# A two-layer kernel on eight cores: block 1's reciprocal, its last gated unit, the last layer-norm rows and the slot fills change places

## The chip, the cores and the metric

The kernel runs on the 8 cores of one Trainium2 chip. Each core has five engines with queues of their own: TensorE (PE; its weight loads are listed as PEld), VectorE (DVE), ScalarE (ACT), GpSimd (POOL) and SyncE (SP), which here only issues DMAs. They meet through semaphores. The metric is the device time of the slowest core in microseconds (us). Two cores of different chunks do the same instructions on different rows; the batch has 2 sequences of 1024 tokens, four cores share a sequence, and every core computes all of layer 0 for its sequence and layer 1's queries for its own 256 tokens.

## What is computed

```python
xn = _layernorm(x)
x = x + _L0_attn_ref(xn, ...) + _L0_ffn_ref(xn, ...)
xn = _layernorm(x)
x = x + _L1_attn_ref(xn, ...) + _L1_ffn_ref(xn, ...)
# L0 attention: k = k / (gj_cumprod + 1e-08);  q = q / (p_cum + 1e-08);  k = k * p_exp;  softmax over 1024 keys, one head
# L0 feed-forward: h = silu(x @ w1) * (x @ w2);  gelu(h @ h1);  gelu(h @ h2);  h @ w3
# L1 attention: a convolution over tokens, 16 heads;  L1 ffn: 16-head attention, then 8 experts, two chosen per token
```

## The kernel before

**Layer 0** works in two blocks of 512 tokens (block 0 and block 1) and eight tiles of 128 tokens (rows qt 0 to 7 of the attention). The tables `BESIDE` and `TAIL` say which *units* of the feed-forward stand beside which attention row. A unit `("z", n, k)` is a gated unit of block n: two products on PE, a Silu on ACT, then on DVE the product of the two (`glu_done`). `("h1", n, k)` and `("h2", n, k)` are hidden products with a Gelu, `("y", n)` the last product, `m1` and `m2` the attention's own MLP. Units take turns in three banks of PSUM (banks 5 to 7), so a unit on PE waits until the unit that last used its bank has been read; `y` of block 0 waits for the DVE product of `z(1,0)`, and `z(1,2)` for that of `z(1,1)`.

For row qt, PE makes the scores (L923, L925), DVE finds the maximum (`peak`, L554), ACT the Exp (L1408), PE turns the probabilities (L935), ACT copies them (L1415) and PE forms the weighted sum (`weigh`, L945), which DVE keeps (L563). Block 1's gates are prepared on DVE beside rows 0 to 2: `weights`, `inverses` (whose last instruction is a reciprocal over 128x512, L511), `gate_queries`, `gate_keys`. ACT holds one table of functions at a time; a change from Exp to Silu or Gelu is an ACT_TABLE_LOAD (L1270).

**Between the layers** (`TAIL`, `keys_values`) PE finishes `m2` of block 1 (L816), DVE adds it to the tokens, takes the statistics of the four tiles (L379, L382), ACT the root, and DVE normalises them (L387) into `stage`. PE then picks the core's own 256 normalised rows by products with `picked_ident` (L986), ACT copies them, PE transposes the block (L795), and the own queries (L991) and the keys (L994) follow. The keys are split into three bf16 parts: ACT copies the first (`k_hi_kept`), DVE makes the two others (`split_rest`, L594 to L596). Between these steps DVE runs `convolve` (L603 to L607).

**The slots and the ring.** Layer 1 first fills twenty *slots* (`SLOTS`): a slot is three products on PE (six for a query slot), and one copy on ACT (two for a query slot). Then come the *ring* items: a *peak* is two products of 512 columns on PE (L1089) whose maximum DVE takes (L641), and eight peaks make one group, whose maxima POOL splits into bf16 parts (`split`, L1637 to L1641), PE turns (L1096), DVE copies (L648) and SP stores into the query slots. `RING_START` holds the first eleven peaks and the first turn, and `FILLS` says how many slot fills PE does after each. When all slots are kept, the main loop starts: 64 steps, each with two key-score products (L1111), one or two ring items, and the sums (L1125), while ACT takes the Exps (L1510). The convolution's keys, values and queries (L1042, L1054, L1064) stand beside steps 2 to 6. SP stores the convolution's keys and queries and loads them into the second set of slots (`store_conv`, `load_conv`), which the peaks of group 4 read.

The order on each engine is that of the code; nothing reorders it.

Of the kernel before, what the change touches and what calls it, by code (L numbers as in the profile page):

```python
# [24 lines left out]
P = 128  # L25
# [35 lines left out]
FIRST_PAIRS = 5  # L61


AHEAD = 11
FILLS = (1, 1, 1, 1, 1, 1, 1, 4, 1, 2, 1, 2)
# [13 lines left out]
def parts(kind, n, first=0, end=FC):  # L79
# [8 lines left out]
          ([("z", 1, 1), ("y", 0, 0)], parts("z", 1, 2, 4)), (parts("h1", 1, 0, 2), parts("h1", 1, 2, 3) + [("fold", 0, 0)]),  # L88
# [3 lines left out]
EARLY_BANKS, LATER_BANKS = range(2, 8), range(5, 8)  # L92


def unit_banks():
# [7 lines left out]
    later = [u for pair in BESIDE for units in pair for u in units] + [u for units in TAIL for u in units]  # L103
    fixed = {("qk", 0, 0), ("qk", 1, 0), ("turn", 0, 0)}
# [90 lines left out]
def build(nc, t, out):  # L195
    ctx = ExitStack()
    with ctx:
# [6 lines left out]
        def flat(a):  # L204
# [72 lines left out]
        picked_ident = sb("picked_ident", [P, CHUNKS * P])[:, :]  # L277
# [35 lines left out]
            "l_var l_rs l_n l_t_psum l_t_kept own_ready lk_ready lq_ready lv_ready k_hi_kept q_hi_kept k_parts_kept own_psum slots_ready slots_kept picked own_t_psum "  # L313
# [48 lines left out]
        def slot_bank(i):  # L362

            return (2, 3)[i % 2] if i < FIRST_SLOTS else (4, 7)[i % 2]
# [8 lines left out]
        def _(dve):  # L373
# [56 lines left out]
            def unit(kind, n, k=0):  # L430
# [36 lines left out]
                elif kind == "m2":  # L467

                    dve.wait_ge(S["m2_ready"], n + 1)
                    v.tensor_tensor(x_tok[:, blk(n)], x_tok[:, blk(n)], ps[:, bank, :], ALU.add).then_inc(S["m2_kept"], 1)  # L470
                    dve.wait_ge(S["m2_kept"], n + 1)
                    stats(n, x_of[n], "l_var")
                    if n == 0:
                        layer1_norm(0)

            def layer1_norm(s):
                if s == 0:
                    dve.wait_ge(S["glu_done"], 2 * FC)
                    normalise(s, x_of[s], lambda j: stage[:, s, tile(j)], "l_rs", s + 1, "l_n")
                else:  # L480
                    first_norm(s, x_of[s], lambda j: stage[:, s, tile(j)], 5, "l_n")
# [22 lines left out]
            def inverses(b):  # L504
# [5 lines left out]
                link(v.tensor_tensor(inverse[b], zc[:, blk(b)], offset[b], ALU.mult))  # L510
                link(v.reciprocal(inverse[b], inverse[b]))  # L511
# [33 lines left out]
            inverses(0)  # L545
# [27 lines left out]
            beside = {0: (rope, decay), 1: (weights, inverses), 2: (gate_queries, gate_keys), 3: (lambda n: add_biases(0),),  # L573
                      4: (add_biases,)}
# [42 lines left out]
            split_rest(0, 0, "k_hi_kept", ps[:, 1, :], k_parts, blk(0), "k_parts_kept")  # L617
            convolve(0)
            split_rest(0, 0, "q_hi_kept", ps[:, 0, OWN:2 * OWN], q_parts, slice(0, OWN), "q_parts_kept")
            split_rest(1, 1, "k_hi_kept", ps[:, 1, :], k_parts, blk(1), "k_parts_kept")  # L620
            convolve(1)
            def add_bias():

                dve.wait_ge(S["own_t_psum"], 1)
                v.tensor_tensor(tiled(xb_own), tiled(ps[:, 6, 0:OWN]), rep("bo", OT), ALU.add).then_inc(S["xb_ready"], 1)
# [98 lines left out]
            def expert_bias():  # L724
# [5 lines left out]
            beside = {9: (add_bias,),  # L730
                      36: (lambda: heads_out(0),), 45: (expert_norm,), 47: (expert_normed,), 49: (keep_out1,),
# [11 lines left out]
            for item in RING_START:  # L743
                ring_work(*item)
# [45 lines left out]
        def _(pe):  # L790
# [21 lines left out]
            def last(bank, src, weights, ready):  # L812

                for j in range(BT):
                    for fc in range(FC):
# [1009 lines left out]
```

## Time and profile before

| what | us |
|---|---|
| median of 3 runs | 316.78 (316.49 to 317.01) |
| profiled execution, its own time | 316.8 |
| its span (slowest of the 8 cores, core 2) | 315.0 |
| spans of cores 0 to 7 | 312.9, 313.1, 315.0, 312.8, 313.2, 312.9, 314.9, 313.0 |
| busy on core 2: PE, DVE, ACT, POOL | 289.0, 193.0, 198.4, 50.1 |
| chain that ended last, shares | PE 71%, DVE 13%, ACT 9%, issue 3%, DMA 2% |

The times of the trace count from the span's start. In a row of the *timeline*, the columns are the start, the time from the first start to the last end of the merged instructions, the engine, the line, the operation, what it writes and reads, their shape and count, and in brackets the idle time of the engine just before and what ended it. In a row of the *windows* they are the stretch, its length, then the busy time (with the count of instructions) of PE, PEld, DVE, ACT and POOL, the clock granted to PE (1.00 is 2.4 GHz), the DMA engines' share and GB/s. Core 2 is read unless core 0 is named.

### The profile page before, as it was taken

What the parts mean: (1) busy time and instruction counts of PE and PEld (TensorE: products, weight loads), DVE (VectorE), ACT (ScalarE), POOL (GpSimd) and SP (SyncE); (2) the same over time, 40 slices, a digit from 0 to 9 for tenths busy, and PEclk for the clock granted to TensorE, in tenths of its full rate; (3) what the DMA queues carried; (4) which work ended last, traced back from release to release, by engine and by line L of the source; (5) the groups of instructions that cost most, each with busy time, mean ns of one, the idle gap of its engine ahead of it and who ended that gap; (6) DMA issues with size and microseconds to landing.
All of it is one profiled execution on the core that took longest, in us unless ns stands there. A gap on an engine that the chain in (4) does not pass through costs nothing.

```text
span 315.0 us, 4777 instructions; the slowest of 8 cores (312.8 to 315.0 us)
## 1 busy us (share of the span) xinstructions
PE 289.0 (92%) x1754; PEld 163.9 (52%) x1768; DVE 193.0 (61%) x358; ACT 198.4 (63%) x366; POOL 50.1 (16%) x87
## 2 busy tenths in 40 slices
PE   7999989968999997998889799999999898989993
PEld 2555534535554555866534345543434444448993
DVE  4868994996407110445977485688888994514214
ACT  2579866754634727344467766667778889885452
POOL 0092050030005004210422610101101102000000
PEclk9999999999999999999979999999999999999998
DMA  6985010000003000062000081100100000000000
GB/s 138 321 274 128 2 62 37 0 2 0 0 0 102 0 0 1 2 205 63 1 1 0 1 256 49 19 11 4 22 5 2 2 1 3 0 2 0 3 0 17
DMA packets 11367, 13.67 MB, mean 43 GB/s; under 512 B 5192, under 2 KB 8272, under 8 KB 10960
## 3 DMA queue, kind: packets, MB, share of 16 engines
q1 hardware_dynamic: 11344, 13.37, 15.0%
q8 instruction: 14, 0.23, 0.3%
q14 instruction: 9, 0.07, 0.1%
HBM read 12.86 MB, written 0.46 MB: 42 GB/s over the span
## 4 chain that ended last, share of the span: by engine, by line
PE 71%; DVE 13%; ACT 9%; issue 3%; DMA 2%; SPq 0%; ACTq 0%; DVEq 0%
PE ps L809 14%; PE ps L1089 7%; PE ps L1111 6%; PE ps L1125 6%; ACT qk L1510 6%; PE ps L1194 5%; PE ps L816 5%; PE ps L1244 4%; PE ps L802 4%; PE ps L1015 3%; DVE neg_m L641 3%; PE ps L945 2%; PE ps L881 2%; PE ps L923 2%; DMA cst<-in_consts 2%
## 5 line engine op out<-in xcount | busy, mean ns | idle before, releaser
L641 DVE TENSOR_REDUCE neg_m<-ps 128x1 f32<-128x1024 f32 x64 | 75.9, 1221 | 19.6 <-PE ps L1089 19.4
L1510 ACT ACTIVATE qk<-ps 128x512 f32<-128x512 f32 (+1 forms) x128 | 73.1, 600 | 17.5 <-PE ps L1111 17.0
L809 PE MATMUL ps<-we,wf 128*128 128x512 f32 x128 | 57.6, 595 | 1.2 <-ACT we L1304 1.2
L809 PEld LDWEIGHTS ps<-we,wf 128*128 128x128 f32 x128 | 23.3, 190 | 26.6 <-issue 25.8
L1270 ACT ACT_TABLE_LOAD x23 | 29.5, 1283 | 1.1 <-PEq L1818 0.7
L1111 PE MATMUL ps<-qslot,kslot 128*128 128x256 bf16 x128 | 24.4, 275 | 1.3 <-issue 1.3
L1111 PE MATMUL ps<-qk,kslot 128*128 128x256 bf16 x128 | 23.0, 275 | 0.4
L1111 PEld LDWEIGHTS ps<-qslot,kslot 128*128 128x128 bf16 x128 | 10.2, 97 | 20.4 <-ACT qk L1510 8.4
L1125 PE MATMUL ps<-qk,wf 128*32 128x256 f32 x256 | 20.5, 391 | 0.0
L1546 ACT ACTIVATE qk<-ps,cols 128x256 f32<-128x256 f32 x32 | 12.9, 474 | 11.7 <-PE ps L1194 11.7
L1089 PE MATMUL ps<-kslot,qk 128*128 128x512 bf16 x58 | 17.8, 380 | 1.7 <-DVE neg_m L641 1.1
L1089 PE MATMUL ps<-kslot,qslot 128*128 128x512 bf16 x57 | 18.0, 392 | 1.4 <-ACT kslot L1458 0.9
L802 PE MATMUL ps<-big,wf 128*128 128x512 f32 x32 | 15.3, 604 | 2.6 <-issue 2.6
L1194 PE MATMUL ps<-stage_t,we 128*128 128x256 f32 x64 | 16.4, 389 | 0.0
L554 DVE TENSOR_REDUCE nm<-ps 128x1 f32<-128x128 f32 (+7 forms) x8 | 6.1, 759 | 16.6 <-PE ps L925 16.5
L765 DVE SCALAR_TENSOR_TENSOR stage<-ps,gates,stage 128x128 f32<-128x128 f32 x14 | 4.3, 347 | 19.0 <-PE ps L1244 19.0
L1244 PEld LDWEIGHTS ps<-we,qk 128*128 128x128 f32 x128 | 15.3, 192 | 0.3
L1244 PE MATMUL ps<-we,qk 128*128 128x128 f32 x128 | 15.4, 275 | 0.0
L1015 PE MATMUL ps<-big,we 128*128 128x512 bf16 x47 | 13.8, 408 | 1.5 <-DVE big L596 1.0
L1111 PEld LDWEIGHTS ps<-qk,kslot 128*128 128x128 bf16 x128 | 9.7, 98 | 10.6 <-ACT qk L1510 5.1
L1637 POOL CAST m_split<-neg_m 128x8 bf16<-128x8 f32 x8 | 1.5, 191 | 85.3 <-DVE neg_m L641 85.3
L1458 ACT ACTIVATE kslot<-ps,cst 128x512 bf16<-128x512 f32 x16 | 11.0, 688 | 5.4 <-PE ps L1015 5.2
(235 smaller groups left out, 457.8 us busy)
## 6 DMA issues: line engine op xcount, KB each, us to landing
we<-in_L_ffn_We SPq DMA_DIRECT2D x2, 1024.0 KB, 7.2
wf<-in_wf SPq DMA_DIRECT2D x1, 1280.0 KB, 17.6
rot<-in_rot SPq DMA_DIRECT2D x1, 1024.0 KB, 12.8
wf<-in_wf SPq DMA_DIRECT2D x1, 1024.0 KB, 15.5
w<-in_w SPq DMA_DIRECT2D x1, 960.0 KB, 10.1
we<-in_sel_k SPq DMA_DIRECT2D x1, 768.0 KB, 5.3
we<-in_sel_q SPq DMA_DIRECT2D x1, 768.0 KB, 5.1
w<-in_w SPq DMA_DIRECT2D x1, 580.0 KB, 12.3
```

The costliest lines, as they stand in the source:

```text
L641: v.tensor_reduce(neg_m[:, g % 2, at:at + 1], pair, AX.X, ALU.max, negate=True).then_inc(S["ring_free"], 1)
L802: ins = mm(ps[:, b, :], wf[:, WF[w] + fc * P:WF[w] + (fc + 1) * P], xn_t[:, blk(n)], start=True, stop=True)
L809: ins = mm(ps[:, bank, :], wf[:, at:at + P], src[:, blk(fc)], start=fc == 0, stop=fc == FC - 1)
L816: ins = mm(ps[:, bank, tile(j)], src[:, fc * BLK + j * P:fc * BLK + (j + 1) * P], weights[:, fc * D:(fc + 1) * D], start=fc == 0, stop=fc ...
L1015: ins = mm(ps[:, bank, :], sel_k[:, at:at + P], k_parts[:, part, blk(s)], start=part == 0, stop=part == PARTS - 1)
L1089: ins = mm(ps[:, bank + f, :], qslot[a][:, own_slot(h), tile(qt)], kslot[a][:, h // 2, blk(f)], start=True, stop=True)
L1111: ins = mm(ps[:, score_bank(n), pair * OWN:(pair + 1) * OWN], kslot[a][:, h // 2, tile(s)], qslot[a][:, own_slot(h), :], start=True, stop= ...
L1125: ins = mm(ps[VW * i:VW * (i + 1), 7, 0:OWN], va[a][:, s, GH * (g % GROUPS) + i, :], probs_of(a, step, (i % 2) * 2 * OWN + (i // 2) * OWN, ...
L1194: ins = mm(ps[:, 2 * (e % 2) + half, m * OWN:(m + 1) * OWN], we1[:, at:at + P], o1_t, start=True, stop=True)
L1244: ins = mm(ps[:, bank, tile(j)], qk[:, e % 2, fc * OWN + j * P:fc * OWN + (j + 1) * P], we2[:, at:at + D], start=fc == 0, stop=fc == FC - 1)
L1270: nc.scalar.add_instruction(mybir.InstLoadActFuncSet(name=nc.get_next_instruction_name(), act_func_set_id=TABLES[name], ins=[], outs=[]))
L1510: fn(probs_of(a, step, par * 2 * OWN, 2 * OWN), ps[:, score_bank(n), :], ACT.Exp, scale=HEAD_SCALE[a]).then_inc(S["probs_done"], 1)
```

## The change

In layer 0, `inverses` is cut in two: the product stays beside row 1, the reciprocal (`invert`) goes behind the maximum of row 3 and the keeping of row 1. `z(1,3)` leaves its place and stands behind the weighted sum of row 2 (`BEHIND`). On ACT the Silu of `z(1,1)` stands ahead of the Exp of row 3. `h1(1,0)` and `h1(1,1)` go behind the transposes of row 3.

VectorE, from block 1's offsets to the first key gate, before:

```order
L507 TENSOR_SCALAR big<-big 128x512
L510 TENSOR_TENSOR big<-big 128x512
L511 RECIPROCAL big<-big 128x512
L452 SCALAR_TENSOR_TENSOR we<-ps,cols,stage 128x512
L559 RECIPROCAL sm<-sm 128x1
L554 TENSOR_REDUCE nm<-ps 128x1
L563 SCALAR_TENSOR_TENSOR big<-ps,sm,big 128x128
L452 SCALAR_TENSOR_TENSOR we<-ps,cols,stage 128x512
L457 TENSOR_TENSOR rot<-ps,rows 128x512
```

Here the wide reciprocal (L511) stands ahead of both gatings (`we<-ps,cols,stage`: first `z(1,0)`, then `z(1,1)`) and of the maximum of row 3 (`nm`). The same place on VectorE after:

```order
L531 TENSOR_SCALAR big<-big 128x512
L534 TENSOR_TENSOR big<-big 128x512
L459 SCALAR_TENSOR_TENSOR we<-ps,cols,stage 128x512
L586 RECIPROCAL sm<-sm 128x1
L581 TENSOR_REDUCE nm<-ps 128x1
L590 SCALAR_TENSOR_TENSOR big<-ps,sm,big 128x128
L537 RECIPROCAL big<-big 128x512
L459 SCALAR_TENSOR_TENSOR we<-ps,cols,stage 128x512
L464 TENSOR_TENSOR rot<-ps,rows 128x512
```

The wide reciprocal moved behind four instructions, one of them the gating of `z(1,0)`.

Between the layers, `m2` of block 1 is added and measured row by row from two banks (`last_rows`), block 0's transposes go ahead of it, block 1's transposes start tile by tile, and the own queries come from the transposed block by four products with picked weights (`own_wq`, made on POOL); `picked_ident`, the own-row products and their copy go. The own rows for the residual (`xb_own`) are now summed on POOL from `stage`. `convolve(0)` goes behind the splits, `convolve(1)` behind the first eight maxima.

TensorE, from the last `m1` products of block 1 to the first slot fill, before:

```order
L881 MATMUL ps<-stage_t,w 128x512 x4
L816 MATMUL ps<-w,qk 128x128 x16
L795 MATMUL ps<-cst,stage 128x128 x4
L978 MATMUL ps<-big,w 128x512
L998 MATMUL ps<-w,big 128x128 x4
L986 MATMUL ps<-picked_ident,stage 128x128 x8
L795 MATMUL ps<-cst,stage 128x128 x4
L991 MATMUL ps<-big,w 128x256
L994 MATMUL ps<-big,w 128x512
L1015 MATMUL ps<-big,we 128x512 x3
```

L816 is `m2` of block 1, L986 the picking of own rows, L991 the query product, L1015 the first slot. The same place on TensorE after:

```order
L911 MATMUL ps<-stage_t,w 128x512 x4
L1007 MATMUL ps<-cst,stage 128x128 x4
L845 MATMUL ps<-w,qk 128x128 x16
L1015 MATMUL ps<-big,w 128x512
L1031 MATMUL ps<-w,big 128x128 x4
L1007 MATMUL ps<-cst,stage 128x128 x4
L1023 MATMUL ps<-big,own_wq 128x256 x4
L1027 MATMUL ps<-big,w 128x512
L1048 MATMUL ps<-big,we 128x512 x3
```

Block 0's four transposes moved ahead of `m2` of block 1 (the sixteen 128x128 products), the eight own-row products are gone, and the query product has become four.

The last five slots (`RING_FILLS`) are filled beside steps 0 to 4 of the main loop, through bank 6; the convolution's steps move from 2 to 6 to 5 to 9. VectorE between the splits and the first turned maxima, after (before, lines 603 to 607 stood once between the splits and once ahead of all the maxima):

```order
L634 TENSOR_SCALAR big<-big,cols 128x512
L636 SCALAR_TENSOR_TENSOR big<-big,cols 128x511
L638 SCALAR_TENSOR_TENSOR big<-big,cols 128x511
L667 TENSOR_REDUCE neg_m<-ps 128x1 x8
L634 TENSOR_SCALAR big<-big,cols 128x512
L636 SCALAR_TENSOR_TENSOR big<-big,cols 128x512
L638 SCALAR_TENSOR_TENSOR big<-big,cols 128x512
L674 COPY m_t<-ps 24x128
```

The second `convolve` now stands where POOL splits the same eight maxima. POOL's two memsets and both sums of own rows stand behind the splits of groups 0 and 1. SP loads the first experts' weights and stores the convolution behind the turn of group 1, and starts `load_conv(0)` only behind the turn of group 2.

```diff
+RING_FILLS = 5
-FILLS = (1, 1, 1, 1, 1, 1, 1, 4, 1, 2, 1, 2)
+FILLS = (1, 1, 1, 1, 1, 1, 1, 3, 0, 1, 1, 0)
+UNFILLED = len(SLOTS) - RING_FILLS
-          ([("z", 1, 1), ("y", 0, 0)], parts("z", 1, 2, 4)), (parts("h1", 1, 0, 2), parts("h1", 1, 2, 3) + [("fold", 0, 0)]),
+          ([("z", 1, 1), ("y", 0, 0)], parts("z", 1, 2, 3)), ([], parts("h1", 1, 0, 3) + [("fold", 0, 0)]),
+BEHIND = ("z", 1, 3)
...
+            return (2, 3)[i % 2] if i < FIRST_SLOTS else (4, 7)[i % 2] if i < UNFILLED else 6
...
+            def last_rows(bank):
+                for j in range(BT):
+                    row = x_of[1](j)
+                    dve.wait_ge(S["m2_ready"], 2 + j)
+                    v.tensor_tensor(row, row, ps[:, 3 if j % 2 else bank, tile(j)], ALU.add).then_inc(S["m2_kept"], 1)
+                    dve.wait_ge(S["m2_kept"], 2 + j)
+                    link(v.bn_stats(st[:, 1, j, :], row))
+                    ins = v.bn_aggr(mv[:, 1, j, :], st[:, 1, j, :])
...
+                if qt == 2:
+                    invert(1)
                 units(*BESIDE[qt][0])
...
+                if qt == 2:
+                    unit(*BEHIND)
...
-            convolve(0)
             split_rest(0, 0, "q_hi_kept", ps[:, 0, OWN:2 * OWN], q_parts, slice(0, OWN), "q_parts_kept")
-            split_rest(1, 1, "k_hi_kept", ps[:, 1, :], k_parts, blk(1), "k_parts_kept")
-            convolve(1)
+            split_rest(1, 0, "k_hi_kept", ps[:, 1, :], k_parts, blk(1), "k_parts_kept")
+            convolve(0)
...
             for item in RING_START:
+                if item == ("turn", 0):
+                    convolve(1)
                 ring_work(*item)
...
+                    pe.wait_ge(S["m2_kept"], 1 + BT)
+                    normed_turned(1)
+                    pe.wait_ge(S["picked"], 2 * CHUNKS)
                     pe.wait_ge(S["l_t_kept"], 2)
+                    for c in range(CHUNKS):
+                        ins = mm(ps[:, 0, OWN:2 * OWN], own_wq[:, tile(c)], x3_t[:, c * OWN:(c + 1) * OWN], start=c == 0,
+                                 stop=c == CHUNKS - 1)
...
+            steps = (*((n, lambda n=n: fill_slots(UNFILLED + n, UNFILLED + n + 1)) for n in range(RING_FILLS)),
+                     (5, lambda: conv_keys(0)), (6, lambda: conv_keys(1)), (7, lambda: conv_values(0)),
+                     (8, lambda: conv_values(1)), (9, conv_queries), (36, lambda: gather(0)), (39, lambda: project(0, "o", "wo_ready")),
...
+                if g == 0:
+                    act.wait_ge(S["xb_ready"], 1)
...
                 if n == 0:
-                    own_rows()
+                    clear_values()
+                    pool.wait_ge(S["l_n"], 1 + BT)
+                    link(own_rows(xb_own, flat(stage)))
...
-                if g == 0:
+                if g == 1:
                     sp.wait_ge(S["slots_kept"], len(SLOTS))
                     load_first_layers(0)
                     load_second_layers(half)
-                if g == 1:
                     store_conv()
+                elif g == 2:
                     load_conv(0)
-                elif g == 2:
                     load_conv(1)
```

## Rows read from the trace of the kernel before

**Rows 1.** Windows, core 0, four us at the start of the ring.

```profile
160.00:164.00 4.00, 4.00 (x20) 1.82 (x19) 4.00 (x4) 3.19 (x5) 0.00 (x0) 1.00 0.00 0
```

**Rows 2.** Windows, core 2, the same stretch.

```profile
160.00:164.00 4.00, 4.00 (x13) 1.50 (x12) 2.50 (x3) 2.29 (x3) 0.00 (x0) 0.61 0.00 0
```

**Rows 3.** Timeline, DVE: reciprocal of block 1, gating of z(1,0), keeping of row 1.

```profile
65.29 3.35 DVE L511 RECIPROCAL big<-big 128x512 f32<-128x512 f32 x1
68.68 0.75 DVE L452 SCALAR_TENSOR_TENSOR we<-ps,cols,stage 128x512 f32<-128x512 f32 x1
...
70.14 0.34 DVE L563 SCALAR_TENSOR_TENSOR big<-ps,sm,big 128x128 f32<-128x128 f32 x1
```

**Rows 4.** Timeline, PE: z(1,1), y of block 0, z(1,2), z(1,3), h1(1,0) and h1(1,1).

```profile
65.88 1.96 PE L802 MATMUL ps<-big,wf 128*128 128x512 f32 x4 [1.44 <-issue]
69.49 3.84 PE L816 MATMUL ps<-wf,we 128*128 128x128 f32 x32 [1.66 <-DVE we L452]
...
74.00 1.95 PE L802 MATMUL ps<-big,wf 128*128 128x512 f32 x4 [0.35 <-issue]
76.78 1.95 PE L802 MATMUL ps<-big,wf 128*128 128x512 f32 x4 [0.82 <-issue]
...
80.39 7.11 PE L809 MATMUL ps<-we,wf 128*128 128x512 f32 x16
```

**Rows 5.** Timeline, PE: m2 of block 1, own rows, keys of block 1, convolution's queries.

```profile
141.89 3.81 PE L816 MATMUL ps<-w,qk 128*128 128x128 f32 x32 [0.87 <-ACT qk L1318]
...
149.54 2.02 PE L986 MATMUL ps<-picked_ident,stage 128*128 128x128 f32 x16 [0.70 <-issue]
...
152.69 1.12 PE L994 MATMUL ps<-big,w 128*128 128x512 f32 x2
...
196.58 1.99 PE L1064 MATMUL ps<-big,rot 128*128 128x256 f32 x8
```

**Rows 6.** Timeline, DVE: normalising of blocks 0 and 1, statistics, key split, convolution.

```profile
141.26 1.11 DVE L387 TENSOR_SCALAR stage<-big,mv,rs 128x128 f32<-128x128 f32 x4 [1.56 <-POOL rs L1579]
...
146.46 0.87 DVE L379 BATCH_NORM_STATS2 st<-big 128x6 f32<-128x128 f32 x4
...
148.32 1.11 DVE L387 TENSOR_SCALAR stage<-big,mv,rs 128x128 f32<-128x128 f32 x4
...
155.78 0.68 DVE L594 TENSOR_TENSOR stage<-ps,big 128x512 f32<-128x512 f32 x1
...
158.08 0.75 DVE L605 SCALAR_TENSOR_TENSOR big<-big,cols 128x512 f32<-128x512 f32 x1
```

**Rows 7.** Timeline, PE of core 0: first two peaks, first key scores.

```profile
159.11 0.59 PE L1089 MATMUL ps<-kslot,qslot 128*128 128x512 bf16 x2 [0.87 <-ACT kslot L1458]
...
160.19 0.59 PE L1089 MATMUL ps<-kslot,qslot 128*128 128x512 bf16 x2
...
177.71 0.60 PE L1111 MATMUL ps<-qslot,kslot 128*128 128x256 bf16 x4 [1.33 <-issue]
```

**Rows 8.** Timeline, DVE of core 0: the first eight maxima.

```profile
159.74 9.14 DVE L641 TENSOR_REDUCE neg_m<-ps 128x1 f32<-128x1024 f32 x8 [0.48 <-PE ps L1089]
```

**Rows 9.** Timeline, POOL of core 0: the last of the five instructions of split(0).

```profile
170.03 0.19 POOL L1641 CAST m_split<-m_rest 128x8 bf16<-128x8 f32 x1
```

**Rows 10.** Timeline, ACT of core 0: the last query slot's two copies.

```profile
176.41 1.19 ACT L1464 ACTIVATE qslot<-ps 48x512 bf16<-48x512 f32 x2
```

**Rows 11.** Timeline, DVE: an addition of two tensors in SBUF.

```profile
96.88 0.66 DVE L465 TENSOR_TENSOR big<-big 128x512 f32<-128x512 f32 x1
```

**Rows 12.** Timeline, POOL: one small instruction beside that addition, and alone.

```profile
97.05 0.58 POOL L1578 TENSOR_SCALAR sd<-mv 128x4 f32<-128x4 f32 x1 [30.67 <-DVE mv L382]
...
139.79 0.24 POOL L1578 TENSOR_SCALAR sd<-mv 128x4 f32<-128x4 f32 x1 [8.73 <-DVE mv L382]
```

**Rows 13.** Windows: the last stretch in which the DMAs of load_conv(1) move bytes.

```profile
212.70:212.90 0.20, 1.00 0.39 61
```

**Rows 14.** Timeline, PE: the first peak of group 4.

```profile
214.03 0.59 PE L1089 MATMUL ps<-kslot,qk 128*128 128x512 bf16 x2
```

More of the change, by code:

```diff
@@ L480, in layer1_norm @@
                 else:
-                    first_norm(s, x_of[s], lambda j: stage[:, s, tile(j)], 5, "l_n")
+                    dve.wait_ge(S["sd_ready"], 5)
+                    link(v.reciprocal(rs[:, s, :], sd[:, s, :]))
+                    for j in range(BT):
+                        v.tensor_scalar(stage[:, s, tile(j)], x_of[s](j), mv[:, s, j, 0:1], rs[:, s, j:j + 1], ALU.subtract,
+                                        ALU.mult).then_inc(S["l_n"], 1)
             ones = one_col[:, 0:1].to_broadcast([P, BLK])
@@ L810, in hidden, with last @@
                 ins.then_inc(S[ready], 1)
-            def last(bank, src, weights, ready):
+            def last(bank, src, weights, ready, other=None):
                 for j in range(BT):
+                    if other and j >= 2:
+                        pe.wait_ge(S["m2_kept"], j)
                     for fc in range(FC):
-                        ins = mm(ps[:, bank, tile(j)], src[:, fc * BLK + j * P:fc * BLK + (j + 1) * P],
+                        ins = mm(ps[:, other if other and j % 2 else bank, tile(j)], src[:, fc * BLK + j * P:fc * BLK + (j + 1) * P],
                                  weights[:, fc * D:(fc + 1) * D], start=fc == 0, stop=fc == FC - 1)
-                ins.then_inc(S[ready], 1)
+                    if other or j == BT - 1:
+                        ins.then_inc(S[ready], 1)
             def unit(kind, n, k=0):
@@ L958, in _ @@
                 weigh(qt)
+                if qt == 2:
+                    unit(*BEHIND)
             scores(KT - 1)
@@ L967, in _, with normed_turned @@
             weigh(KT - 1)
+            def normed_turned(s):
+                for j in range(BT):
+                    pe.wait_ge(S["l_n"], s + 1 + (j if s else 0))
+                    ins = nc.tensor.transpose(ps[:, (0, 7)[s], tile(j)], stage[:, s, tile(j)], ident)
+                ins.then_inc(S["l_t_psum"], 1)
             def keys_values(s):
                 pe.wait_ge(landed["w1"], 16)
-                pe.wait_ge(S["l_n"], s + 1)
-                if s:
-                    pe.wait_ge(S["m2_kept"], BLOCKS)
                 if s == 0:
-                    turn(0, lambda j: stage[:, 0, tile(j)]).then_inc(S["l_t_psum"], 1)
                     pe.wait_ge(S["l_t_kept"], 1)
@@ L980, in keys_values @@
                 else:
[L982 to L991 removed]
+                    pe.wait_ge(S["m2_kept"], 1 + BT)
+                    normed_turned(1)
+                    pe.wait_ge(S["picked"], 2 * CHUNKS)
                     pe.wait_ge(S["l_t_kept"], 2)
+                    for c in range(CHUNKS):
+                        ins = mm(ps[:, 0, OWN:2 * OWN], own_wq[:, tile(c)], x3_t[:, c * OWN:(c + 1) * OWN], start=c == 0,
+                                 stop=c == CHUNKS - 1)
+                    ins.then_inc(S["lq_ready"], 1)
                     pe.wait_ge(S["k_parts_kept"], 1)
@@ L1025, in fill_slots @@
                     ins.then_inc(S["slots_ready"], 1)
-            for units in TAIL:
-                for u in units:
-                    unit(*u)
+            for u in [*TAIL[0], *TAIL[1]]:
+                unit(*u)
+            normed_turned(0)
+            for u in TAIL[2]:
+                unit(*u)
             keys_values(0)
@@ L1422, in _ @@
                     units(BESIDE[qt][0][:1])
+                if qt == 2:
+                    units(BESIDE[qt][0][:1])
                 exps_0(qt + 1)
-                if qt != 1:
+                if qt not in (1, 2):
                     units(BESIDE[qt][0])
@@ L1566, in _ @@
             g.tensor_copy(mask_b[:, :], cst[:, CST["mask"]:CST["mask"] + P]).then_inc(S["consts"], 1)
-            for c in range(CHUNKS):
-                g.tensor_scalar(picked_ident[:, tile(c)], ident, pick(c), None, ALU.mult).then_inc(S["picked"], 1)
             words = lambda slot: slot.rearrange("p u t -> p (u t)").bitcast(F32)
@@ L1604, in _ @@
                     S["picked"], 1)
+            for c in range(CHUNKS):
+                g.tensor_scalar(own_wq[:, tile(c)], wcol("q"), pick(c), None, ALU.mult).then_inc(S["picked"], 1)
             pool.wait_ge(S["h2_ready"], BLOCKS * FC)
```

101 lines of the change are left out of this document (47 added, 54 removed).

## The prediction

> **What bounds the kernel now.** The page's chain of waits comes first: TensorE carries 71% of it, so time is won where TensorE waits or where something is made shorter on the engine that it waits for. Three such places lie in the reach of this change. At 65 to 74 us VectorE is late: the wide reciprocal of 3.35 us stands ahead of the gating of z(1,0) [rows 3], and y of block 0 waits 1.66 us for that gating, then z(1,2) 0.35 and z(1,3) 0.82 us [rows 4]. At 142 to 159 us, between the layers, a chain through all engines ends in the split of block 1's keys on VectorE, which starts at 155.78 [rows 6]. And from the first peak to the first key scores TensorE feeds slots and peaks for 18.60 us (159.11 to 177.71 on core 0), the last 1.33 of them waiting for the last slot's copies [rows 7]. The windows of two cores show a fourth thing: on core 2 the clock granted to TensorE falls to 0.61 on average at 160 to 164 us, while core 0 keeps 1.00 there [rows 1, 2]. Cores 2 and 6 end at 315.0 and 314.9, the other six between 312.8 and 313.2 (the table of spans). So the fall costs the slowest core 1.9 us.
>
> **The change part by part.**
>
> *Layer 0, the reciprocal.* In the new order VectorE reaches the gating of z(1,0) when its Silu is done. The products of z(1,1) wait for the same Silu and start at 65.88 [rows 4], so the gating starts at about 65.8. The gating, the small reciprocal, the maximum and the keeping take from 68.68 to 70.48 now [rows 3], 1.8 us, and end at 67.6; the wide reciprocal ends at 71.0, the gating of z(1,1) at 71.7. TensorE finishes z(1,1)'s products at 67.84, does y at once instead of at 69.49, and is through y and the transposes at about 71.7, in time for z(1,2) at 71.9. That is 2.1 us ahead of 74.00 [rows 4]. From there to h1(1,0) TensorE takes 6.39 us now, 0.82 of them in the wait for the Silu of z(1,2) [rows 4]. The weighted sum of row 2, moved ahead of z(1,3), fills most of that wait; I take 0.7. Sum: **-2.8 us** (bounds: 2.1 if the sum doesn't fit in, 2.9 if it fills all). The reciprocal itself is hidden behind y; if y's cover were gone it would cost its 3.35 again. What follows, h1 and h2 with scores between, is TensorE's own work, so the gain is carried on. The Silu ahead of the Exp of row 3 costs nothing: the Exp is needed only by transposes that stand behind y. The two h1 units that now stand behind the transposes of row 3 are the same work in another order.
>
> *Between the layers.* Block 0's normalised rows are ready at 142.37 [rows 6]; their transposes now stand ahead of m2 of block 1, which starts at about 142.85 and not at 141.89 [rows 5]: a loss of 0.95. It ends at 146.5 rather than 145.7. Behind it come 2.62 us to the start of block 1's normalising at 148.32 [rows 6], mostly an addition, statistics (0.87 for four tiles [rows 6]), their aggregation and a root. Only the last tile's share is still behind m2. I take off 1.3, half of it (bounds: 0.65, the statistics alone, and 1.9). So block 1 is normalised at 148.9 where it was at 149.43. But the picking of own rows, 2.02 us on TensorE [rows 5], no longer stands ahead of block 1's transposes, and these run tile by tile; the block is transposed and copied at 149.7. The four-part query product takes its place: 1.99, the price of the convolution's queries, which have the same shape [rows 5]. Keys of block 1 start at 151.7, where they started at 152.69. The product (1.12 with its tail [rows 5]) and ScalarE's copy, about half a us, lead to the split. Today VectorE is late there, since convolve(0) and the query split stand in between; with convolve(0) behind the splits it starts at once, at 153.35 and not at 155.78: **-2.4 us** (bounds: -1.0, what the keys gain, and -3.2). The first peak comes as much earlier.
>
> *The start of the ring.* Counted from the first peak, VectorE's first eight maxima end at 9.77 on core 0 (159.74 plus 9.14, less 159.11 [rows 7, 8]), and POOL's five instructions end 1.34 us behind them, at 170.22 [rows 9]. Now convolve(1) starts on VectorE at that very moment: one scaling and two additions of 0.75 each [rows 6]. Whether the two engines shut each other out is the unknown of this sum. The nearest row: a small POOL instruction took 0.58 us while VectorE added two tensors from SBUF (96.88 to 97.54), ending just behind it, against 0.24 us alone [rows 11, 12]. Each of VectorE's three instructions would so hold up one of POOL's; I take 1.35 us, near the whole of convolve(1) (bounds: 0 and 2). POOL is then done at 12.5. TensorE turns the maxima, and does two pairs of peak and slot at 1.08 us each [rows 7]; the last slot is a query slot, whose two copies take 1.19 [rows 10]. Key scores start at 16.15, where they started at 18.60: -2.45. Five slots now stand in the main loop, where TensorE is the busy engine: three of a pair's five products each, 0.65, so +3.25 in all. ScalarE's copy of each hides behind the next step's products. Sum: **+0.8 us** (bounds: -0.6 and +1.4). Two transposes and an addition that leave step 9 are not counted.
>
> *Moved, costed at nothing.* POOL's value memset and own rows come behind split(0), and ScalarE's first keeping of sums (step 7) now waits for them. Behind that wait stand all Exps, so a late POOL would stop the loop; but POOL is through these some ten steps' work before, and between splits it idles. The convolution runs three steps later, and load_conv(0) now starts behind the turn of group 2, as load_conv(1) does today. Those DMAs end at 212.90, and the first peak of group 4 comes at 214.03 [rows 13, 14]: 1.1 us to spare, by the same steps.
>
> *The clock.* With less waiting ahead of the ring I take it that no core's clock falls to 1.2 GHz there: **-1.9 us** on the slowest core (bounds: 0 and -1.9).
>
> Sum against the profiled execution, 316.8 with its span of 315.0 and 1.8 around it, which is the median too: -2.8 -2.4 +0.8 -1.9 = -6.3, so **310.5 us**.
>
> **The rivals.**
>
> *POOL and VectorE don't disturb each other* at convolve(1): the ring starts 1.35 us earlier, 309.1. For it speaks that the row shows another kind of VectorE instruction; against it, that all three read SBUF as that addition does. The Trainium skill, page "SBUF — State Buffer", section "Who interferes with whom", says that a VectorE instruction with two SBUF inputs, or in a two-port mode, and a GpSimd instruction that reads SBUF exclude each other for the whole instruction. By that rule the time is 310.5; read as holding for the plain addition of the row alone, it is 309.1. The row agrees with it (0.58 against 0.24); no row here shows it for a scaling or for three instructions in turn.
>
> *The clock still falls on one core.* New waits of TensorE stand at 141 us (1.4, for block 0's rows) and ahead of the first turn (2.0, if POOL is late). If they bring the fall on any core, its 1.9 comes back: 312.4. For it: two of eight cores have it now at the end of such a stretch. Against: six don't, and the wait ahead of the ring gets shorter. The Trainium skill, page "TensorE: Matmul & The Clock Gate", section "What's actually happening", says that activity releases the throttle; by that any new idle stretch can bring it.
>
> *The change does not do what it says in layer 0*: the gating of z(1,0) still waits, for its Silu or for POOL's product of the same time, and TensorE starts y no earlier; then the 2.8 is not had, 313.3. Against it: the products of z(1,1) at 65.88 prove the Silu done.
>
> *Slower than before: the convolution's slots come too late.* SP's queue now holds the expert weights, the stores, the turn of group 2 and then load_conv(0). If the loads land more than 1.1 us late, the first peak of group 4 stands, and with it TensorE, us for us. It eats the whole gain from 7.4 us of delay on; ten us would give 319.4. Against it: the weights are loaded some ten steps ahead.
>
> **How the numbers follow.** Forecast 0.50; no disturbance 0.15; the clock 0.22; layer 0 without gain 0.08; the loads 0.03; the last 0.02 for no change by other causes. A range from 308.8 to 312.7 holds the first three with most of their bounds, about 0.82. What a measurement of this kernel can tell from no change is some 0.2%, 0.6 us. Faster by more: 0.95; within it 0.02; slower 0.03.
>
> **What would show it.** Right: y of block 0 begins on TensorE at 67.9 with no wait, h1(1,0) at about 77.6; the wide reciprocal begins at 67.6; the key split of block 1 begins 5.2 us earlier than 155.78; split(0) on POOL takes about 2.7 us and the first key scores come 16 us behind the first peak; no window below 1.00 on PEclk between 140 and 180. Wrong: a wait of TensorE on the convolution's loads at the first peak of group 4, a wait of ScalarE for the own rows at step 7, or fills in the main loop that wait for ScalarE's copies.

## The result, and the profile after

| | before | after |
|---|---|---|
| time, median of 4 runs (us) | 316.83 (316.49 to 317.01) | 313.59 (313.28 to 313.88) |
| ratio | | 0.9896, 95% interval 0.9880 to 0.9913 |
| profiled execution and its span | 316.8 and 315.0 (core 2) | 313.28 and 311.5 (core 6) |

The gain is 3.2 us, half of the 6.3 forecast; the time lies above the range. All times here and below are medians of the runs in which no die's clock was lower throughout (one run each of e5 and e7 and two of e9 are left out for it). The table of spans of after shows two kinds of cores:

```profile
core 0: 310.6 us, clock 0.992
core 1: 309.8 us, clock 0.999
core 2: 311.4 us, clock 0.990
core 3: 310.9 us, clock 0.990
core 4: 309.3 us, clock 0.997
core 5: 309.7 us, clock 0.999
core 6: 311.5 us, clock 0.995
core 7: 309.6 us, clock 0.996
```

Cores 0, 2, 3 and 6 are the four on which the clock granted to TensorE falls in 168 to 172 us, to 0.57 to 0.61 in the mean of that window; it was cores 2 and 6, at 158 to 164 us, before ([rows 2] is core 2). The level that it falls to is 1.2 GHz: on cores 0 and 2 the window from 170 to 172 us shows 0.50. In after, every core keeps 1.00 from 136 to 166 us, so the old fall is gone and this is a new one. The windows of core 6 (columns as in [rows 1]):

```profile
164.00:168.00 4.00, 1.98 (x9) 0.49 (x7) 3.22 (x5) 2.54 (x4) 2.26 (x6) 1.00 0.00 0
168.00:172.00 4.00, 4.00 (x15) 1.83 (x16) 2.21 (x3) 0.69 (x1) 4.00 (x2) 0.57 0.01 2
172.00:176.00 4.00, 3.06 (x24) 1.34 (x23) 3.17 (x4) 3.11 (x6) 3.63 (x5) 1.00 0.00 0
```

The same window of core 7, whose clock does not fall:

```profile
168.00:172.00 4.00, 3.10 (x20) 1.79 (x19) 3.48 (x3) 2.43 (x5) 3.90 (x3) 1.00 0.02 6
```

TensorE's timeline of core 6 shows what stands just ahead: a wait of 1.86 us for POOL's `split(0)`, then the turn (L1132), and behind it a peak and a slot at half speed (three slot products in 1.49 us, where two slots ahead of the wait do six in 1.53). The key scores are L1147 (they answer to [rows 7]):

```profile
164.54 1.53 PE L1048 MATMUL ps<-big,we 128*128 128x512 bf16 x6 [0.16 <-ACT qslot L1498]
167.93 0.23 PE L1132 MATMUL ps<-ident_b,m_split 128*24 128x128 bf16 x1 [1.86 <-POOL m_split L1678]
168.09 0.97 PE L1125 MATMUL ps<-kslot,qslot 128*128 128x512 bf16 x2
168.85 1.49 PE L1048 MATMUL ps<-big,we 128*128 128x512 bf16 x3
...
173.44 0.60 PE L1147 MATMUL ps<-qslot,kslot 128*128 128x256 bf16 x4 [0.90 <-issue]
```

And POOL's timeline of core 6, the five instructions of `split(0)`, 0.19 to 0.21 us each before (the last of them is in [rows 9]):

```profile
165.39 0.37 POOL L1674 CAST m_split<-neg_m 128x8 bf16<-128x8 f32 x1 [26.38 <-DVE neg_m L667]
165.85 0.72 POOL L1675 TENSOR_TENSOR m_rest<-neg_m,m_split 128x8 f32<-128x8 f32 x1
166.63 0.71 POOL L1676 CAST m_split<-m_rest 128x8 bf16<-128x8 f32 x1
167.42 0.20 POOL L1677 TENSOR_TENSOR m_rest<-m_rest,m_split 128x8 f32<-128x8 f32 x1
167.69 0.19 POOL L1678 CAST m_split<-m_rest 128x8 bf16<-128x8 f32 x1
```

VectorE runs `convolve(1)` from 165.24 to 167.29, and POOL's first three instructions each end 0.04 to 0.07 us behind one of its three.

Cut at five instructions of TensorE, the slowest core of before against the slowest of after, each stretch a difference of starts in the timelines:

| stretch | before, core 2 | after, core 6 | change | forecast |
|---|---|---|---|---|
| start to the products of z(1,1) | 65.88 | 66.22 | +0.34 | 0 |
| to m2 of block 0 | 67.96 | 65.49 | -2.47 | -2.8 |
| to the first peak | 25.63 | 23.78 | -1.85 | -2.4 |
| to the first key scores | 20.30 | 17.95 | -2.35 | -4.35 (-2.45 ring, -1.9 clock) |
| to the first peak of group 4 | 34.26 | 37.30 | +3.04 | +3.25 |
| to the end | 100.97 | 100.76 | -0.21 | 0 |
| span | 315.0 | 311.5 | -3.5 | -6.3 |

Where the clock doesn't fall, the fourth stretch is 18.60 before and 16.28 after: -2.32.

### The profile page after: what moved, and what is told of

Read it like the earlier page. It is cut to its first block, busy times and chain, and to the rows that moved or that the text cites. A ratio compares the mean times of both kernels' runs of the same rounds, so it can differ in the third digit from the quotient of the medians.

```text
span 311.5 us, 4761 instructions; the slowest of 8 cores (309.3 to 311.5 us)
## 1 busy us (share of the span) xinstructions
PE 286.4 (92%) x1742; PEld 163.4 (52%) x1756; DVE 192.7 (62%) x360; ACT 196.7 (63%) x365; POOL 57.3 (18%) x95
## 4 chain that ended last, share of the span: by engine, by line
PE 74%; DVE 11%; ACT 8%; issue 4%; DMA 1%; POOL 1%; ACTq 0%; DVEq 0%; POOLq 0%
PE ps L836 17%; PE ps L1125 7%; PE ps L1147 6%; PE ps L1160 6%; DVE neg_m L667 5%; ACT qk L1542 5%; PE ps L1224 5%; PE ps L829 5%; PE ps L845 5%; PE ps L1274 4%; PE ps L977 3%; PE ps L955 2%; PE ps L881 2%; PE ps L1048 2%; DMA big<-in_L_attn_x 1%
## 5 line engine op out<-in xcount | busy, mean ns | idle before, releaser
L1147 PE MATMUL ps<-qslot,kslot 128*128 128x256 bf16 x128 | 24.4, 275 | 0.9 <-issue 0.9
L1147 PE MATMUL ps<-qk,kslot 128*128 128x256 bf16 x128 | 23.0, 275 | 0.4
L1147 PEld LDWEIGHTS ps<-qslot,kslot 128*128 128x128 bf16 x128 | 10.6, 98 | 19.5 <-ACT qk L1542 7.0
L1125 PE MATMUL ps<-kslot,qslot 128*128 128x512 bf16 x60 | 18.9, 395 | 1.5 <-ACT kslot L1492 0.9
L1147 PEld LDWEIGHTS ps<-qk,kslot 128*128 128x128 bf16 x128 | 9.7, 98 | 10.5 <-ACT qk L1542 5.1
L1048 PE MATMUL ps<-big,we 128*128 128x512 bf16 x45 | 12.9, 397 | 1.1 <-DVE big L627 0.6
```

Of the source, the lines that this page charges most:

```text
L1048: ins = mm(ps[:, bank, :], sel_k[:, at:at + P], k_parts[:, part, blk(s)], start=part == 0, stop=part == PARTS - 1)
L1125: ins = mm(ps[:, bank + f, :], qslot[a][:, own_slot(h), tile(qt)], kslot[a][:, h // 2, blk(f)], start=True, stop=True)
L1147: ins = mm(ps[:, score_bank(n), pair * OWN:(pair + 1) * OWN], kslot[a][:, h // 2, tile(s)], qslot[a][:, own_slot(h), :], start=True, stop= ...
```

## The experiments

All are edits of the changed kernel, three rounds each. "Falls" counts the cores whose clock falls behind the turn in the profiled execution (in the last few us of the span it falls on every core of every run, before and after alike); "key scores" is their distance from the first peak on cores without a fall, "wait" that of TensorE for POOL ahead of the turn. The ratio compares runs on one chip and is to be preferred to a difference of times.

| run | time (us) | ratio to before (95%) | spans | wait ahead of the turn | key scores | falls |
|---|---|---|---|---|---|---|
| after | 313.59 | 0.9896 (0.9880 to 0.9913) | 309.3 to 311.5 | 1.86 | 16.28 | 4 |
| e1 | 311.04 | 0.9817 (0.9802 to 0.9832) | 308.2 to 309.3 | 0.65 | 15.06 | 0 |
| e2 | 312.27 | 0.9854 (0.9839 to 0.9868) | 308.9 to 310.3 | 0.57 | 16.28 | 0 |
| e3 | 311.21 | 0.9822 (0.9807 to 0.9836) | 308.1 to 309.4 | 0.26 | 15.82 | 0 |
| e4 | 312.41 | 0.9868 (0.9847 to 0.9890) | 308.7 to 310.4 | 1.86 | 16.28 | 1 |
| e5 | 314.68 | 0.9942 (0.9925 to 0.9959) | 311.0 to 312.9 | 1.86 | 16.28 | 5 |
| e6 | 313.03 | 0.9898 (0.9865 to 0.9931) | 310.0 to 311.2 | 0.97 | 19.69 | 0 |
| e7 | 312.87 | 0.9895 (0.9853 to 0.9938) | 309.4 to 311.6 | 1.86 | 16.28 | 6 |
| e8 | 309.20 | 0.9779 (0.9739 to 0.9819) | 306.5 to 307.4 | none | 14.86 | 0 |
| e9 | 314.03 | 0.9919 (0.9900 to 0.9938) | 309.5 to 312.3 | 2.34 | 16.36 | 5 |

**e1: `convolve(1)` away from `split(0)`.**

```diff
             for item in RING_START:
-                if item == ("turn", 0):
-                    convolve(1)
                 ring_work(*item)
...
-            beside = {36: (lambda: heads_out(0),), 45: (expert_norm,), 47: (expert_normed,), 49: (keep_out1,),
+            beside = {2: (lambda: convolve(1, (0,)),), 4: (lambda: convolve(1, (1, 2)),), 36: (lambda: heads_out(0),),
+                      45: (expert_norm,), 47: (expert_normed,), 49: (keep_out1,),
```

> convolve(1) leaves the place beside split(0) and stands beside steps 2 and 4 of the main loop. Theory: its three instructions on VectorE hold up POOL's split, and the wait of TensorE ahead of the first turn (1.86 us) that follows from it brings the fall of the clock on cores 0, 2, 3 and 6. Then split(0) takes 1.3 us and not 2.5, the wait shrinks to about 0.6, the first key scores come about 15.1 us behind the first peak where an undisturbed core needs 16.3 now, no core's clock falls; undisturbed spans go from 309.7 to 308.5, the slowest core from 311.5 to about 308.7, the time from 313.6 to about 310.7. Rival, the falls come from the waits between the layers (140 to 155 us) and not from this one: the turn is 1.2 us earlier, but some cores still fall and the time is about 312.4. Rival, no lock between the two engines: split(0) stays at 2.5 us and nothing changes.

POOL's timeline of core 6 in this run:

```profile
165.35 0.19 POOL L1675 CAST m_split<-neg_m 128x8 bf16<-128x8 f32 x1 [26.39 <-DVE neg_m L670]
165.62 0.21 POOL L1676 TENSOR_TENSOR m_rest<-neg_m,m_split 128x8 f32<-128x8 f32 x1
165.89 0.19 POOL L1677 CAST m_split<-m_rest 128x8 bf16<-128x8 f32 x1
...
166.43 0.19 POOL L1679 CAST m_split<-m_rest 128x8 bf16<-128x8 f32 x1
```

`split(0)` takes 1.27 us instead of 2.49, turn and key scores come 1.22 earlier, no clock falls. The loop gives 0.3 back, as `convolve(1)` now stands there. So the lock (VectorE's instructions hold up POOL's) is shown, and with the wait the fall has gone too; whether by the wait or by the lock itself is for e2 and e9.

**e2: the wait stays on POOL's side, TensorE is kept busy in it.**

```diff
                 filled += FILLS[i]
+                if i == 2 * GH - 1:
+                    for part in range(2 * PARTS):
+                        mm(ps[:, 6, :], sel_k[:, part * P:(part + 1) * P], k_parts[:, 0, blk(0)], start=True, stop=True)
```

> Six more products of 512 columns (bank 6, read by nobody) behind the last slot ahead of the first turn, about 1.3 us of work in the wait of 1.86; convolve(1) and POOL stay as they are. Theory, this wait of TensorE brings the fall: the turn stays 12.4 us behind the first peak, no core shows a granted clock below 1.00 at 164 to 176, all spans lie at 309 to 310, the time goes from 313.6 to about 311.8. Rival, the falls come from the waits between the layers or from elsewhere: some cores still fall, the slowest span stays at 311.5, the time at 313.6.

TensorE's timeline of core 6 (L1242 are the added products):

```profile
165.01 1.46 PE L1242 MATMUL ps<-big,we 128*128 128x512 bf16 x6
167.04 0.23 PE L1132 MATMUL ps<-ident_b,m_split 128*24 128x128 bf16 x1 [0.57 <-POOL m_split L1681]
167.20 0.61 PE L1125 MATMUL ps<-kslot,qslot 128*128 128x512 bf16 x2
167.64 0.81 PE L1048 MATMUL ps<-big,we 128*128 128x512 bf16 x3
```

The turn stands where it was, 12.45 us behind the first peak, and POOL is as late; yet every window of all cores from 136 to 184 us has PEclk 1.00, and six products that nobody reads make the kernel 1.3 us faster. The expected 311.8 was missed by 0.5: I had not counted that z(1,1), before any of this, begins between 65.3 and 66.2 us on the cores of one execution, and the odd cores have something of their own (e7).

**e9: the wait without the lock.** As e1, and two of the three fills go behind the turn:

```diff
-FILLS = (1, 1, 1, 1, 1, 1, 1, 3, 0, 1, 1, 0)
+FILLS = (1, 1, 1, 1, 1, 1, 1, 1, 2, 1, 1, 0)
```

> As the run in which convolve(1) stands in the main loop (POOL undisturbed, no fall on any core), but two of the three fills behind the eighth peak go behind the turn, so that TensorE again has nothing to do ahead of the turn, for about 1.9 us, with no lock on POOL. Theory, the wait itself brings the fall, whoever causes it: the turn stays at 11.2 us behind the first peak, on some three to five of the eight cores the granted clock falls right behind it and the key scores come 1.1 to 1.7 us later than on the others; slowest span 1.0 (the fills behind the turn) plus up to 1.7 above the 309.3 of that run, time about 313. Rival, the fall came from POOL and VectorE working side by side: no core falls, spans about 309.5 to 310.3, time about 312.

TensorE's timeline of core 2:

```profile
166.15 0.23 PE L1133 MATMUL ps<-ident_b,m_split 128*24 128x128 bf16 x1 [2.34 <-POOL m_split L1679]
166.30 2.68 PE L1049 MATMUL ps<-big,we 128*128 128x512 bf16 x6
168.78 1.06 PE L1126 MATMUL ps<-kslot,qslot 128*128 128x512 bf16 x2
```

and its windows:

```profile
164.00:166.00 2.00, 0.00 (x0) 0.00 (x0) 0.76 (x1) 0.62 (x1) 0.89 (x5) 1.00 0.00 0
166.00:168.00 2.00, 1.85 (x6) 0.73 (x7) 0.21 (x1) 0.26 (x1) 1.94 (x2) 0.60 0.00 0
168.00:170.00 2.00, 2.00 (x7) 0.74 (x6) 0.12 (x1) 1.12 (x2) 2.00 (x2) 0.55 0.01 3
```

POOL is undisturbed (the turn comes at 11.24), the wait is longer, and five cores fall, with key scores at 17.83 to 18.04 instead of 16.36. The time is 1.0 above the 313 expected, as the slowest core is an odd one (e7) with a fall. Here it is the standstill of TensorE that brings the fall, whoever causes it.

**e3: two slots back into the wait.**

```diff
-RING_FILLS = 5
-FILLS = (1, 1, 1, 1, 1, 1, 1, 3, 0, 1, 1, 0)
+RING_FILLS = 3
+FILLS = (1, 1, 1, 1, 1, 1, 1, 5, 0, 1, 1, 0)
```

> Two of the five slots that stand in the main loop go back ahead of the first turn, into the same wait (RING_FILLS 3, five fills behind the eighth peak). Theory: they cost nothing there and 0.67 us each in the main loop, so undisturbed spans go from 309.7 to about 308.3, and with the wait filled no core's clock falls: the time from 313.6 to about 310.2. Rival, the falls have another origin: about 312.2. Rival, ScalarE's copies of the added slots hold up the last query slot, and the key scores come later by what the loop gains: undisturbed spans stay at 309.7.

No fall. From the first peak to the first peak of group 4 core 4 takes 52.40 us instead of 53.36: 0.96 won of the 1.34 expected for two slots, and the time is 311.21 for 310.2. Of the 0.96, 0.44 lie ahead of the key scores (they wait 0.46 us for the store of the turned maxima, where they waited 0.90 for the last query slot's copies) and 0.52 behind them: out of the loop, a slot gave 0.26 us and not 0.67.

**e6: all five slots back.** `RING_FILLS = 0`, and `FILLS` as before the change.

> All five slots go back from the main loop to the ring start (RING_FILLS 0, the fills as before the change). By the prediction's own working a slot costs its 0.65 us on TensorE in either place, so the move gains only what waits it takes away. Theory: the main loop up to group 4 loses 3.0 to 3.3 us, the key scores start about 2.6 us later, undisturbed spans are 0.4 to 0.7 shorter (309.2 on the late cores); the fourth fill ahead of the turn leaves about 1.2 of the 1.86 us of wait. If that is short enough that no clock falls, the time is about 312; if some cores still fall, about 313.2. Rival, the fills are worth the move by themselves: undisturbed spans 0.5 or more longer, 313.5 to 314.5.

No clock falls, with a wait of 0.97. My theory of the size missed: the key scores come 3.4 us later, not 2.6 (7.23 behind the turn, as before the change), the rest of the core's time is 2.3 shorter (core 4: 135.67 against 137.99), so a core without a fall loses 1.1. That is what the rival said of the spans; the time is level with after by the ratio, as the falls are gone. With `convolve(1)` where it is, the move of the slots into the loop is thus worth 1.1 us. Move, `convolve(1)` and whatever else changed there, from the first peak to the end and without a fall, cost 0.4 us on core 4 (154.27 against 153.84) and 1.0 on core 5 (154.89 against 153.86): the prediction's +0.8 lies between.

**e4: block 0's transposes behind m2 of block 1.**

```diff
-            normed_turned(0)
             for u in TAIL[2]:
                 unit(*u)
+            normed_turned(0)
```

> The transposes of block 0 go back behind m2 of block 1. By the prediction's term (their wait costs 0.95 us ahead of m2) the first peak comes about 1 us earlier and the time falls by about 1. Theory now: the wait comes back behind m2, as the copy of the transposed block (0.7 us) ahead of the keys of block 0, and block 1's transposes then stand behind the values of block 0; the first peak moves by less than 0.3 us and the time stays within 0.5 of 313.6. Should the wait at 140 us be what brings the later fall of the clock, the falls go: about 312.

m2 of block 1 comes 1.07 us earlier and the first peak only 0.20: the wait went to the keys of block 0 (0.78, for the copy of the transposed block). By the ratio the time is 0.9 us below after. Only core 1 fell in the profiled execution, with the same wait of 1.86 with which 15 of 24 cores fell in after, e5 and e7; runs of 312.14 to 313.34 us fit a fall that comes and goes. Whether this edit makes falls rarer, and so whether the waits at 140 us have a share in them, stays open.

**e5: the reciprocal back beside row 1.** `invert` behind `inverse_products` beside row 1, the orders of TensorE and ScalarE as changed.

> Only the wide reciprocal of block 1 goes back beside row 1; the orders of TensorE and ScalarE stay as changed. By the prediction, the reciprocal is 2.1 of the 2.8 us of layer 0, the weighted sum ahead of z(1,3) the rest: y of block 0 waits again about 1.7 us for the gating, z(1,1) to m2 of block 0 takes about 67.4 us instead of 65.49, all spans are about 1.9 longer, the time about 315.4. Rival: the reciprocal is worth less than 1 us, since the gating of z(1,0) waits for its Silu or for POOL anyway, and the order of TensorE brought the gain: 314.4 or less.

z(1,1) to m2 of block 0 takes 67.03 us instead of 65.49 (expected 67.4): the reciprocal is worth 1.54, and the orders of TensorE and ScalarE, which stay changed here, the other 0.93 of 2.47. TensorE's timeline of core 6 shows y's old wait back (against none in after), and z(1,2) following without one:

```profile
69.83 3.84 PE L843 MATMUL ps<-wf,we 128*128 128x128 f32 x32 [1.66 <-DVE we L459]
73.50 0.49 PE L965 MATMUL ps<-cst,qk 128*128 128x128 f32 x3
73.83 1.88 PE L827 MATMUL ps<-big,wf 128*128 128x512 f32 x4
```

**e7: `load_conv(0)` back behind the turn of group 1.** It moves from the branch of group 2 to that of group 1, behind `store_conv()`.

> load_conv(0) goes back behind the turn of group 1 on SP's queue; nothing else changes. Theory: in the changed kernel cores 1, 3, 5 and 7 wait at the first peak of group 4 for these loads (0.43 us and what the standstill costs around it), and the stretch from the first key scores to that peak is 37.6 us there against 37.1 on cores 2 and 4: now all cores take 37.1 to 37.3, the odd cores' undisturbed spans are 0.5 shorter; the time, set by a core whose clock fell, moves by 0 to -0.4 from 313.6. Rival: the loads wait for the conv steps, which stand three steps later, not for the turn of group 2: the odd cores still take 37.6.

The odd cores take 37.26 us from the key scores to the first peak of group 4, 37.6 in after, against 37.1 to 37.3 on the even ones: these loads were 0.4 of the difference. The time cannot tell it, since it is set by the cores that fell, and six did.

**e8: four edits together.** `convolve(1)` in pieces behind the eleven peaks and beside steps 2 and 4, four fills behind the eighth peak with `RING_FILLS = 4`, e4 with block 1's transposes ahead of block 0's values, and e7.

> Four things at once: convolve(1) in three pieces behind the eleven peaks and beside steps 2 and 4; four fills behind the eighth peak, RING_FILLS 4; load_conv(0) back behind the turn of group 1; and block 0's transposes behind m2 of block 1, with block 1's own right behind the keys of block 0 and ahead of its values. Theory: m2(0) to the first peak takes 22.9 us instead of 23.78, the turn comes 11.3 us behind it with less than 0.3 us of wait, the key scores 14.7 behind it, the stretch to group 4 is 36.5 to 36.8; no clock falls; spans of 306.3 to 307.3, the time about 309. Rival, gains overlap (the pieces of convolve(1) and the maxima crowd VectorE in the first steps, so that what is won ahead of the loop is lost in it): spans of 308, the time 310.3.

309.20 us; by the ratios 7.0 us below the kernel before and 3.7 below the changed one; spans within 0.9 us of each other and no fall. The first peak is 22.83 behind m2 of block 0, the key scores 14.86 behind it. The next stretch is less good than expected: 37.0 to 37.2 us to group 4, not 36.5 to 36.8; the pieces of `convolve(1)` in the loop (+0.3 in e1) and one slot less there (-0.26 by e3) would give 37.1 to 37.3 on an even core, so nothing more is needed to explain it.

## Why the prediction was wrong, step by step

*The clock: this step failed.* "With less waiting ahead of the ring I take it that no core's clock falls to 1.2 GHz there: -1.9 us." The old fall went. In before it stood on core 2 behind three waits in a row:

```profile
156.00 0.81 PE L1023 MATMUL ps<-big,we 128*128 128x256 bf16 x6 [0.66 <-DVE big L596]
157.80 0.81 PE L1015 MATMUL ps<-big,we 128*128 128x512 bf16 x3 [0.98 <-DVE big L596]
159.47 0.79 PE L1089 MATMUL ps<-kslot,qslot 128*128 128x512 bf16 x2 [0.87 <-ACT kslot L1458]
```

After, 0.55 and 0.87 us are left there, without a fall. But one long wait came later, the one that I had written down myself as 2.0 us ahead of the first turn (measured 1.86), and a new fall behind it. Of the missing 2.8 us of span, 2.0 are in this stretch: 1.67 the new fall on core 6 (17.95 against 16.28), 0.2 the old one, which cost 1.70 in the ring (20.30 against 18.60) and not 1.9, and 0.13 the ring itself. e2, the changed kernel without the fall, took 312.27 us, inside the range. The rival "the clock still falls on one core" (312.4) had the place and the price: 1.1 to 1.7 us on the cores that fell (17.39 to 17.95 against 16.28). I gave it 0.22, as the wait ahead of the ring as a whole got shorter; e1, e2, e3, e6 and e9 show that in the new order this one wait decides. The Trainium skill, page "TensorE: Matmul & The Clock Gate", section "What's actually happening", has that the throttled state is the default and activity releases it; e2 agrees, where activity without use was enough to keep 1.00 in all windows from 136 to 184 us. That any new idle stretch can bring the fall was too wide: the new wait of 1.41 us at 140 us left 1.00 on all eight cores.

*Layer 0: right in sum, 0.3 too much.* y begins at 68.01 (forecast 67.9), 1.79 behind z(1,1) and without a wait, as the gating of z(1,0) stands ahead of the wide reciprocal. The reciprocal begins at 68.07 (forecast 67.6, or 67.9 with the later start of this core). VectorE of core 6 after:

```profile
66.23 0.75 DVE L459 SCALAR_TENSOR_TENSOR we<-ps,cols,stage 128x512 f32<-128x512 f32 x1 [0.64 <-ACT stage L1328]
...
68.07 3.35 DVE L537 RECIPROCAL big<-big 128x512 f32<-128x512 f32 x1
```

The products of z(1,2) start 6.09 behind those of z(1,1), 8.12 in [rows 4]: -2.03 for the 2.1 forecast. But the prediction gave all of it to the reciprocal; by e5, where z(1,2) stands 7.62 behind z(1,1), the reciprocal brings 1.53 and the changed orders 0.50, 0.35 of them since z(1,2) no longer waits for the gating of z(1,1). So the Silu ahead of the Exp, entered as costing nothing, brought something. TensorE of core 6 after:

```profile
66.22 1.96 PE L829 MATMUL ps<-big,wf 128*128 128x512 f32 x4 [1.44 <-issue]
68.01 3.73 PE L845 MATMUL ps<-wf,we 128*128 128x128 f32 x32
71.58 0.49 PE L967 MATMUL ps<-cst,qk 128*128 128x128 f32 x3
72.31 1.96 PE L829 MATMUL ps<-big,wf 128*128 128x512 f32 x4 [0.24 <-issue]
74.11 0.83 PE L977 MATMUL ps<-big,rot 128*128 128x128 f32 x6
75.09 1.96 PE L829 MATMUL ps<-big,wf 128*128 128x512 f32 x4 [0.16 <-issue]
```

The weighted sum in the wait of z(1,3) was to bring 0.7 and did: from z(1,2) to the end of the scores TensorE takes 5.71 us for 6.39. The missing 0.24 goes in the step called "the same work in another order": the first three h1 units and the transposes of row 3 take 11.06 us where they took 10.82.

*Between the layers: the direction right, 0.55 too much, and more than half of the gain from something else.* The key split of block 1 starts 20.08 us behind m2 of block 0 (151.79 against 131.71). It was 21.94 behind [rows 6], and I had 19.51. After, TensorE of core 6; L1007 are the transposes, L845 m2, L1023 the query product, L1027 the keys of block 1:

```profile
140.29 0.66 PE L1007 MATMUL ps<-cst,stage 128*128 128x128 f32 x4 [1.41 <-DVE stage L394]
140.78 3.74 PE L845 MATMUL ps<-w,qk 128*128 128x128 f32 x32
...
146.46 1.01 PE L1007 MATMUL ps<-cst,stage 128*128 128x128 f32 x4 [0.19 <-DVE stage L504]
148.24 1.97 PE L1023 MATMUL ps<-big,own_wq 128*128 128x256 f32 x8 [0.78 <-ACT big L1474]
150.04 1.02 PE L1027 MATMUL ps<-big,w 128*128 128x512 f32 x2
```

m2 starts 1.02 later, as forecast (0.95). Block 1's normalising starts 14.26 behind m2 of block 0 (I had 13.96, with m2 0.95 later at its start and only 0.8 at its end), the last transposes and their copy take 1.16 us behind it and not 0.8, and the query product gives 0.2 back (1.80 for 1.99). So the keys of block 1 start only 0.52 earlier (18.33 behind m2 of block 0 for 18.85), where 1.0 was forecast. The larger part comes from VectorE being free, and not by `convolve(0)`: before, that ended at 153.19, as the query split's source came (ScalarE's copy ends at 153.16). What made VectorE late was the cast in the query split, beside POOL's memset of the values. VectorE and POOL of core 2 before:

```profile
153.72 1.68 DVE L595 CAST big<-stage 128x256 bf16<-128x256 f32 x1
...
151.74 3.51 POOL L1612 MEMSET big<- 128x4096 bf16 x1 [10.60 <-DVE big L603]
```

The cast ends 0.15 us behind the memset; in after the same cast takes 0.29 us with POOL idle. The key split of block 1 stood 1.33 us behind its own source before and 0.09 after: 1.24 of the 1.86 won. The prediction moved this memset and costed the move at nothing, so this part of its -2.4 came near by luck. No run puts the memset back; the reading rests on the two traces. e4 adds that the 1.02 by which m2 starts later was not a loss to be charged: taken away, it gives 0.20.

*The start of the ring: right where the clock held.* Key scores at 16.28 for 16.15; `split(0)` 2.5 us for 2.7, as taken from one row [rows 12]. The Trainium skill, page "SBUF — State Buffer", section "Who interferes with whom", on which the prediction leaned there, agrees with after against e1: 0.37, 0.72 and 0.71 us beside the scaling and the two additions, 0.19 to 0.21 without them.

*Five slots in the main loop: the term was mis-sized, and its stretch came near by luck.* +3.25 forecast, 0.65 each; e6 gives 2.3 for the five. From the key scores to the end it is +2.8 on the even cores and +3.4 on the odd ones: about 0.5 more on all of them from something else in the change, which was not traced, and on the odd ones the loads.

*The loads of the convolution: the step "1.1 us to spare" failed in small.* On cores 1, 3, 5 and 7 the first peak of group 4 waits for them [rows 13, 14]. TensorE of core 1 after:

```profile
208.80 0.60 PE L1125 MATMUL ps<-kslot,qk 128*128 128x512 bf16 x2 [0.43 <-DMA kslot<-kb_dram]
```

It is the rival "too late", at its edge and not at ten us. By e7 it costs an odd core 0.4; core 6, the slowest here, has none of it.

*Not foreseen:* the start of layer 0's blocks on the slowest core, +0.34.

## What to carry to other kernels

That waits get shorter in sum is no reason to strike out the clock's price: look for each place in the new order where TensorE stands still for long (1.86 us here) or several times in a row (the three waits before the change), and keep the price in the sum for it, or put work there. What stands free to be moved (slot fills, here) belongs into that standstill before it goes anywhere else. And before two pieces of work are put side by side on VectorE and GpSimd because both have time, ask who waits for either: 2 us of work with no hurry doubled a chain of five small instructions on which everything waited, and in the kernel before a memset that nothing waited for yet held a cast of 0.29 us for 1.39 more.

## What was not expected of the hardware

- The fall does not come on every core with the same wait. A wait of 1.86 us ahead of the turn brought it on 16 of 32 cores (4, 1, 5 and 6 of 8 in after, e4, e5 and e7), one of 2.34 on 5 of 8 (e9), waits of 0.97 or less, or none, on 0 of 40 (e1, e2, e3, e6, e8). That is no limit for a single wait: before the change, three waits of 0.66 to 0.98 us in a row brought it on 2 of 8. Which cores fall changes from run to run; in all four runs of after the slowest core ended at 311.5 us or later, in those of e2 at 310.6 at the latest.
- Of one program, z(1,1) begins between 65.3 and 66.5 us, by core and execution. A difference under a microsecond between two kernels' spans is read from stretches of the same core, not from the spans.
- Odd cores reach the first peak of group 4 up to 0.6 us later than even ones where it hangs on the convolution's loads. Why their loads land later was not tried.
